# Three masked attention stages with fused scores, a halved first exponential, half tiles at the front and late outputs

## What was changed

Scores: one operation makes `y = max(s2, -s1) - nbias`, and the reduce makes `t` from `y` and a quarter of `s2row`, with its minimum as the bias of the exponential; the shift and its two tiny operations go. The first halves of `y` for tiles 0 and 1 are made before `s2row` is whole. The quarter row is made half by VectorE, half by ScalarE. The reciprocal of tile t-1 stands between the two operations of tile t. The first exponential is made in two halves, with two partial denominators that VectorE adds. Tiles 0 to 2 are turned, evacuated and weighed by halves in all three stages, tiles 3 to 7 are evacuated whole. Products go to four PSUM banks in turn, outputs are made four tiles behind, and outputs 4 to 6 after the last evacuation. TensorE turns the next layer's first pair only when six outputs are made. In the third stage, `H` of pair 0 is made earlier, GpSimd adds tiles 1, 3 and 5, and VectorE's last steps stand in another order. The filler transposes behind tile 0 go. `H` has two columns fewer.

```diff
+HALVED = 3
+ACC_RING = 4
...
+    def scalar_quarter(self, act):
+        act.wait_ge(self.s2_made, PAIRS)
+        act.activation(self.m["s2quarter"][:, HALF:N], self.s2row[:, HALF:N], ACT.Copy, scale=0.25).then_inc(self.quarter_made, 1)
+    def vector_steep(self, dve, t, cols=slice(0, N)):
+        dve.scalar_tensor_tensor(out=self.m["y"][:, t % 2, cols], in0=self.s2row[:, cols],
+                                 scalar=self.H[:, t, MINUS_S1:MINUS_S1 + 1], in1=self.nbias[:, t, cols],
+                                 op0=ALU.max, op1=ALU.subtract).then_inc(self.steep_made, 1)
+    def vector_early(self, dve):
+        half = slice(0, HALF)
+        dve.wait_ge(self.s2_made, PAIRS // 2)
+        dve.wait_ge(self.H_made, 1)
+        dve.wait_ge(self.w["nbias_made"], NT)
+        self.vector_steep(dve, 0, half)
+        dve.tensor_scalar(self.m["s2quarter"][:, half], self.s2row[:, half], 0.25, None,
+                          ALU.mult).then_inc(self.quarter_made, 1)
+        self.vector_steep(dve, 1, half)
+    def vector_scores(self, dve, t):
         if t == 0:
             dve.wait_ge(self.s2_made, PAIRS)
-            dve.wait_ge(self.w["nbias_made"], NT)
         if t >= 2:
             dve.wait_ge(self.t_made, t - 1)
...
-    def vector_shift(self, dve, t):
...
-        one = slice(t, t + 1)
-        if t >= 2:
-            dve.wait_ge(self.pr_made, t - 1)
-        dve.scalar_tensor_tensor(out=self.m["t"][:, t % 2, :], in0=self.s2row[:],
-                                 scalar=self.H[:, t, MINUS_S1:MINUS_S1 + 1], in1=self.m["y"][:, t % 2, :],
-                                 op0=ALU.max, op1=ALU.add).then_inc(self.t_made, 1)
-        dve.wait_ge(self.below_made, t + 1)
...
+        if t >= 1:
+            self.vector_rden(dve, t - 1)
+        dve.wait_ge(self.steep_made, t + 3)
+        dve.tensor_tensor_reduce(self.m["t"][:, t % 2, :], self.m["y"][:, t % 2, :], self.m["s2quarter"][:], -STEEP, HIGHEST,
+                                 ALU.add, ALU.min, self.minus_max[:, t:t + 1]).then_inc(self.t_made, 1)
     def vector_rden(self, dve, t):
-        dve.wait_ge(self.pr_made, t + 1)
+        dve.wait_ge(self.pr_made, t + 2)
+        if t == 0:
+            dve.tensor_tensor(self.den[:, 0:1], self.first_den[:, 0:1], self.first_den[:, 1:2],
+                              ALU.add).then_inc(self.den_added, 1)
+            dve.wait_ge(self.den_added, 1)
...
     def vector_hand(self, dve):
+        self.vector_early(dve)
         for t in range(NT):
-            self.vector_max(dve, t)
-            self.vector_shift(dve, t)
             self.vector_scores(dve, t)
-            if t >= 1:
-                self.vector_rden(dve, t - 1)
         for t in range(NT - 2):
-            if t == NT - 3:
+            if t == HALF_TILES - 1:
                 self.vector_rden(dve, NT - 1)
             self.vector_cut(dve, t)
-        for t in range(3):
-            self.vector_finish(dve, t)
-        self.vector_cut(dve, NT - 2)
-        for t in range(3, NT - 1):
-            self.vector_finish(dve, t)
-        self.vector_cut(dve, NT - 1)
-        self.vector_finish(dve, NT - 1)
...
+    @staticmethod
+    def parts(t):
+        return t + 1 + min(t + 1, HALVED) if t >= 0 else 0
+    def scalar_exp(self, act, t):
         m = self.m
         act.wait_ge(self.t_made, t + 1)
-        act.wait_ge(self.shift_made, t + 1)
         if t >= 3:
-            act.wait_ge(self.turn_done, turns * (t - 2))
-        act.activation(m["pr"][:, t % 3, :], m["t"][:, t % 2, :], ACT.Exp, bias=self.shift[:, t:t + 1], scale=STEEP,
+            act.wait_ge(self.turn_done, self.parts(t - 3))
+        if t == 0:
+            for c in range(2):
+                cols = slice(c * HALF, (c + 1) * HALF)
+                act.activation(m["pr"][:, 0, cols], m["t"][:, 0, cols], ACT.Exp, bias=self.minus_max[:, 0:1], scale=-1.0,
+                               accum_out=self.first_den[:, c:c + 1]).then_inc(self.pr_made, 1)
+            return
+        act.activation(m["pr"][:, t % 3, :], m["t"][:, t % 2, :], ACT.Exp, bias=self.minus_max[:, t:t + 1], scale=-1.0,
...
+    def scalar_stage(self, act):
         for t in range(NT):
             self.scalar_exp(act, t)
-            if t >= 1:
+            if 1 <= t <= HALVED:
+                self.scalar_evacuate_half(act, t - 1, 1)
+            elif t > HALVED:
                 self.scalar_evacuate(act, t - 1)
-            if t >= 2:
-                self.scalar_outs(act, t - 2)
+            if t < HALVED:
+                self.scalar_evacuate_half(act, t, 0)
+            if t >= ACC_RING:
+                self.scalar_outs(act, t - ACC_RING)
         self.scalar_evacuate(act, NT - 1)
+    def scalar_hand(self, act):
+        self.scalar_stage(act)
+        for t in range(ACC_RING, NT - 2):
+            self.scalar_outs(act, t)
         for t in range(3):
             self.scalar_exp2(act, t)
...
-        for t in range(NT + 7):
...
+        self.scalar_stage(act)
+        for t in range(ACC_RING, NT - 1):
+            self.scalar_outs(act, t)
+        early(NT)
+        self.scalar_outs(act, NT - 1)
+        early(NT + 1)
...
-        pe.wait_ge(self.pr_made, t + 1)
         if t == 0:
             pe.wait_ge(self.H_made, PAIRS)
...
-        last.then_inc(self.turn_done, 1)
+        for c in range(2):
+            pe.wait_ge(self.pr_made, t + 2 if t > 0 or c == 1 else 1)
+            if t >= 2:
+                pe.wait_ge(self.prT_made, self.parts(t - 3) + c + 1 if t - 2 < HALVED else self.parts(t - 2))
+            for j in range(c * HALF_TILES, (c + 1) * HALF_TILES):
+                last = pe.transpose(self.turned(t)[:, j * P:(j + 1) * P], self.m["pr"][:, t % 3, j * P:(j + 1) * P],
+                                    self.w["ident"])
+            if t < HALVED or c == 1:
+                last.then_inc(self.turn_done, 1)
...
+        pe.wait_ge(self.prT_made, self.parts(t - 1) + c + 1 if t < HALVED else self.parts(t))
+        if c == 0 and t >= ACC_RING:
+            pe.wait_ge(self.out_made, t - ACC_RING + 1)
+        if c == 0 and t in (2, 3) and self.rows_made is not None:
+            pe.wait_ge(self.rows_made, t - 1)
         for j in range(c * HALF_TILES, (c + 1) * HALF_TILES):
             last = pe.matmul(self.acc(t), self.m["prT"][:, t % 2, j * P:(j + 1) * P], self.H[:, j, 0:F],
                              start=(j == 0), stop=(j == NT - 1))
         if c == 1:
             last.then_inc(self.weighed, 1)
-    def tensor_halves(self, pe, early, late):
+    def tensor_weigh(self, pe, t):
+        for c in range(2):
+            self.tensor_weigh_half(pe, t, c)
+    def tensor(self, pe, early, late):
         self.tensor_warm(pe)
         for t in range(NT):
-            self.tensor_turned_halves(pe, t)
-            if t >= 1:
+            self.tensor_turned(pe, t)
+            if 1 <= t <= HALVED:
                 self.tensor_weigh_half(pe, t - 1, 1)
-            self.tensor_weigh_half(pe, t, 0)
+            elif t > HALVED:
+                self.tensor_weigh(pe, t - 1)
+            if t < HALVED:
+                self.tensor_weigh_half(pe, t, 0)
         early(NT)
-        self.tensor_weigh_half(pe, NT - 1, 1)
...
         self.scalar_o2T(act, 3)
         hand.scalar_hand_s2(act, 0)
+        hand.scalar_hand_H(act, 0)
         hand.scalar_hand_s2(act, 1)
         self.scalar_o2T(act, 4)
         hand.scalar_hand_s2(act, 2)
         hand.scalar_hand_s2(act, 3)
-        for p in range(PAIRS):
+        hand.scalar_quarter(act)
+        for p in range(1, PAIRS):
             hand.scalar_hand_H(act, p)
         for k in range(2):
...
         hand.tensor_hand_s2(pe, 0, 1)
+        pe.wait_ge(self.v_made, 8)
+        hand.tensor_hand_H(pe, 0)
         self.tensor_gT(pe, NT - 1)
-        pe.wait_ge(self.v_made, 6)
-        hand.tensor_hand_s2(pe, 1, 4)
+        hand.tensor_hand_s2(pe, 1, 2)
         self.tensor_mlp2(pe, 4)
-        hand.tensor_hand_s2(pe, 2, 2)
-        pe.wait_ge(self.v_made, 8)
+        hand.tensor_hand_s2(pe, 2, 4)
         hand.tensor_hand_s2(pe, 3, 5)
-        hand.tensor_hand_H(pe, 0)
         pe.wait_ge(hand.s2_made, 3)
         hand.tensor_hand_H(pe, 1)
...
...
+                if t == NT - 3:
+                    hand.gpsimd_sum(pool, 1)
+                if t == NT - 2:
+                    hand.gpsimd_sum(pool, 3)
+                    hand.gpsimd_sum(pool, 5)
...
+                        pe.wait_ge(gat1.out_made, NT - 2)
                         nxt.tensor_turn(pe, 0)
...
+                    pe.wait_ge(gat2.out_made, NT - 2)
                     fc.tensor_turn(pe, 0)
...
             gat1.tensor(pe, gat_early(gat2), gat_late(gat2))
-            gat2.tensor_halves(pe, fc_early, fc_late)
```

More of the change, by code:

```diff
@@ L47 @@
 GATS = 3
-HAND_S2 = ((7, 0, 2), (1, 4, 7), (7, 2, 4), (2, 7, 8))
+HAND_S2 = ((7, 0, 2), (1, 2, 4), (7, 4, 7), (2, 7, 8))
 HAND_H_BANKS = (3, 7, 1, 2)
@@ L55 @@
 LOWEST = -3.0e38
+HIGHEST = 3.0e38
 CLIP = 10.0
@@ L58 @@
 SCORE_SCALE = 1.0 / math.sqrt(D)
-S1, MINUS_S1, STEEP_S1 = F, F + 1, F + 2
```

(128 more changed lines are left out.)

49 lines of the change are left out of this document (15 added, 34 removed).

## The program it belongs to

```python
# x: (8, 1024, 128); adj: (1024, 1024), 0 or 1
h = relu(layernorm(x))
Wh = h @ W                                # 128 x 128
e = leaky_relu((Wh @ a[:128]) + (Wh @ a[128:]).T, 0.2)   # 1024 x 1024
e = where(adj > 0, e, -inf)
out = softmax(e, axis=-1) @ Wh
x = x + elu(out)                          # stage 1; stage 2 (gat2): x + out
# fourth layer: h -> relu(h @ w1 + b1) -> unmasked attention, elu, + residual
#   -> o2 = relu(... @ w2 + b2)
#   -> g = masked attention of o2, x = x + relu(elu(elu(g)) + o2)
```

## The kernel as it stood

| what | value |
|---|---|
| median of 3 runs | 243.76 us (243.71 to 243.86) |
| the profiled execution's own time | 243.94 us |
| its span, slowest core | 242.1 us (241.5 to 242.1) |
| TensorE busy | 219.4 us (91%) |
| VectorE busy | 190.3 us (79%) |
| ScalarE busy | 163.4 us (67%) |
| GpSimd busy | 26.1 us (11%) |
| granted TensorE clock | 0.998 on core 0, 0.993 to 0.999 over all |
| L319 VectorE reduce, 128 x 1024, mean of one | 1209 ns |
| L335 VectorE `t`, 128 x 1024, mean of one | 1277 ns |
| L475 ScalarE exponential, 128 x 1024, mean of one | 1149 ns |
| L482 ScalarE evacuation, 128 x 1024, mean of one | 1008 ns |

### Its profile

The page is one execution under the profiler, slowest core; times in us unless marked ns, Lnnn a source line. Parts: engine busy times, 40 slices in busy tenths (PEclk is TensorE's granted clock), DMA queues, the critical chain, the costliest instruction groups (busy, mean ns, idle before and its releaser), DMA issues.

```text
span 242.1 us, 4750 instructions; the slowest of 8 cores (241.5 to 242.1 us)
## 1 busy us (share of the span) xinstructions
PE 219.4 (91%) x1706; PEld 168.7 (70%) x1706; DVE 190.3 (79%) x492; ACT 163.4 (67%) x297; POOL 26.1 (11%) x58
## 2 busy tenths in 40 slices
PE   6798999989889898789997799999999999889990
PEld 6543432435354596589995599988888888679990
DVE  2599898999999797699995999970696634599955
ACT  2248999678888566569975588965404324779992
POOL 1510026000001023000031000130000000000050
PEclk9999999999999999999999999999999999999999
DMA  5897354100034300000000000000000000000002
GB/s 130 244 320 265 109 173 133 44 3 0 3 106 145 100 3 0 0 3 0 3 3 1 0 3 0 3 1 0 4 0 0 0 3 0 0 1 3 0 3 87
DMA packets 4759, 11.46 MB, mean 47 GB/s; under 512 B 384, under 2 KB 2432, under 8 KB 4608
## 3 DMA queue, kind: packets, MB, share of 16 engines
q1 hardware_dynamic: 4736, 11.16, 15.2%
HBM read 10.63 MB, written 0.52 MB: 46 GB/s over the span
## 4 chain that ended last, share of the span: by engine, by line
PE 47%; DVE 25%; issue 14%; ACT 9%; DMA 2%; POOL 1%; DVEq 0%; ACTq 0%; POOLq 0%; SPq 0%
PE psum L933 11%; DVE gat_y L319 7%; PE psum L614 6%; PE psum L1258 5%; PE psum L1286 3%; PE psum L1281 3%; PE psum L605 3%; PE psum L766 3%; ACT att_wt L1343 3%; DVE att_wt L1456 2%; DVE ln_stats L118 2%; DMA x<-in_x 2%; PE psum L728 2%; DVE gat_t L335 2%; PE psum L1173 1%
## 5 line engine op out<-in xcount | busy, mean ns | idle before, releaser
L1456 DVE SCALAR_TENSOR_TENSOR att_wt<-att_wt,clip_high 128x1024 f32<-128x1024 f32 x32 | 37.9, 1225 | 2.7 <-ACT att_wt L1343 2.7
L1343 ACT ACTIVATE att_wt<-psum,bounds 128x1024 f32<-128x1024 f32 x32 | 33.9, 1113 | 6.4 <-PE psum L1258 6.4
L933 PE MATMUL psum<-fc_H,clip_high 128*128 128x257 f32 x128 | 29.4, 380 | 0.0
L933 PEld LDWEIGHTS psum<-fc_H,clip_high 128*128 128x128 f32 x128 | 23.7, 190 | 3.2 <-issue 0.2
L319 DVE CUSTOM_DVE_ANT_0 gat_y<-gat_s2row,nbias 128x1024 f32<-128x1024 f32 x16 | 19.3, 1209 | 4.2 <-ACT gat_s2row L300 4.2
L475 ACT ACTIVATE gat_pr<-gat_t,gat_shift 128x1024 f32<-128x1024 f32 x16 | 18.4, 1149 | 5.8 <-DVE gat_shift L339 5.7
L335 DVE SCALAR_TENSOR_TENSOR gat_t<-gat_s2row,gat_H,gat_y 128x1024 f32<-128x1024 f32 x16 | 20.4, 1277 | 0.0
L1258 PE MATMUL psum<-att_qT,att_kT 32*128 32x256 f32 (+1 forms) x192 | 18.3, 480 | 1.8 <-ACT att_wt L1343 1.7
L139 POOL TENSOR_TENSOR ln_rstd<-ln_var_eps,minus_half 128x2 f32<-128x2 f32 (+1 forms) x13 | 10.2, 788 | 83.3 <-DVE ln_var_eps L126 83.3
L567 PE MATMUL psum<-ident,gat_pr 128*128 128x128 f32 x128 | 16.8, 274 | 1.9 <-ACT gat_pr L475 1.9
L879 ACT ACTIVATE fc_ev<-psum,fc_rden 128x256 f32<-128x256 f32 x8 | 3.8, 474 | 20.3 <-DVE fc_rden L827 20.3
(11 more groups left out here) (178 smaller groups left out, 434.7 us busy)
## 6 DMA issues: line engine op xcount, KB each, us to landing
adj<-in_adjT SPq DMA_DIRECT2D x8, 512.0 KB, 7.8
adj<-in_adj SPq DMA_DIRECT2D x8, 512.0 KB, 4.0
later<-in_later SPq DMA_DIRECT2D x1, 1421.5 KB, 14.5
x<-in_x SPq DMA_DIRECT2D x2, 256.0 KB, 3.9
out_x<-x SPq DMA_DIRECT2D x4, 128.0 KB, 1.8
first<-in_first SPq DMA_DIRECT2D x1, 257.0 KB, 4.4
```

The lines of the kernel that those rows point to most:

```text
L933: last = pe.matmul(self.acc(t), self.prT[:, j, t * P:(t + 1) * P], self.H[:, j, 2:W2 + 3], start=(j == 0), stop=(j == NT - 1))
L1343: act.activation(self.wt[:, u % WT_RING, 2 * p:2 * p + 2, :], self.scores[:, 2 * p:2 * p + 2, :], ACT.Exp, bias=self.w["minus_clip"][:], s ...
L1456: dve.scalar_tensor_tensor(out=wt, in0=wt, scalar=LOWEST_WEIGHT, in1=high, op0=ALU.max, op1=ALU.min).then_inc(self.wt_made, 1)
```

## A guess before measuring

In the masked stages TensorE, VectorE and ScalarE were taken as paced alike, so only stage ends could pay. Losses of 0.65 + 0.5 + 1.1 = 2.2 us, allowing for slack, gave 245.7 us, range 243.6 to 247.2.

## On the chip

Slower: a run takes 0.61% more time than it did.

The changed kernel takes 245.43 us (median of 4 runs, 245.15 to 245.54) against 243.75 us before (243.71 to 243.86). The ratio is 1.0061, 95% interval 1.0048 to 1.0073: slower by 1.7 us. The profiled execution took 245.54 us; its cores spanned 242.6 to 243.8 us at granted clocks of 0.993 to 0.999, as before, so the clock has no part in it. In some executions of several of the kernels here the cores of one die run at a lower granted clock (0.88) and the kernel takes 262 to 264 us; every time given here is a median of the other executions.

The account below looks back on a forecast made before the run.

Parts of the forecast that it names:

- some slack that no row stood for: Over the whole kernel: an allowance, its size not given, between the 2.2 us sum of losses and the 245.7 us forecast.
- In the steady part a lighter VectorE brings nothing: Masked stages: TensorE, VectorE and ScalarE are paced alike, exponentials 2.66 us apart, so only the ends of a stage can pay.
- one loop of about 2.67 us: Masked stages: exponential 1.15, its accumulator, reciprocal, reduce 1.21 and handoffs form a loop, no faster than today's 2.66 us.
- Two half exponentials and the sum of their denominators: Front of a stage: they cost 0.4 us, leaving the second exponential 0.25 to 0.3 us sooner in the first two stages.
- not 0.25 to 0.3: Front of the first two stages: the second exponential was to gain 0.25 to 0.3 us.
- not 0.7: Front of a stage: early halves and the dropped shift bring the first exponential about 0.7 us forward.
- Late outputs lose 0.65 us in stage 1: End of stage 1: outputs 4 and 5, 0.61 us each, delay the next turn and eighth product, 0.6 to 0.7 us lost.
- Stage 2 loses 0.5 us with its halved last product: End of stage 2: one output instruction per tile, but the halved last product is lost, costing 0.5 us.
- Stage 3 loses 1.1 us: Stage 3: second exponential 0.9 us later, two more tail outputs 1.2 us, about 1 us recovered: 1.1 us lost.
- 1 recovered: Tail of stage 3: GpSimd's sums and the earlier last cut recover about 1 us.

## Looking back

### Why the prediction was right, and which step failed

Forecast were 245.7 us (243.6 to 247.2) and, with 0.68, a slower kernel; measured were 245.43 us. The direction came out, by causes that the forecast named. That the number is off by only 0.3 us is in part luck. Its terms were 0.65, 0.5 and 1.1 us for the three stages, less some slack that no row stood for; measured were 0.03, 0.40 and 0.89 us, 1.3 us in all, and where the other 0.4 us lies isn't shown. The largest single cost was not priced where it lies.

The main cause is the place of the reciprocal. VectorE takes its instructions in order, and the reciprocal of tile t-1, which needs exponential t-1, was put ahead of the reduce of tile t, which doesn't. So the reduce of tile 1 starts at 103.18 although its input is complete at 101.98, and the second exponential starts 0.96 us later than it could in each of three stages. With the reciprocal moved behind the reduce, and all else as changed, the kernel took 242.67 us instead of 245.43: 2.8 us (2.6 us by the three stages alone), more than the whole loss. The same order put into the kernel before cost 2.9 us (243.8 to 246.7); there it lengthens every step, exponentials being 2.78 us apart instead of 2.66, and in the changed kernel only the first. The price in both is a dependency, not work: the reciprocal itself takes 0.16 us. Set against the kernel before, the second exponential of stages 1 and 2 would start 1.09 us sooner with the reciprocal behind and starts 0.13 us sooner with it ahead; that of stage 3 would start 0.19 us sooner and starts 0.77 us later.

The Trainium skill, "VectorE: DVE Perf Modes", section "The DRAIN you can't avoid", reports on trn2 that a result read by the next operation of the same engine with no semaphore between them can be stale, and that a semaphore, one operation in between, or a setting that forces strict ordering each remove this. The kernels here have a semaphore in both orders. So the reciprocal isn't needed as a filler between the making of `y` and the reduce, and the trace shows how little it saves there. With it in between, the reduce starts 0.20 us after `y` ends (114.74 + 1.28 = 116.02, then 116.22), and exponentials are 2.60 us apart. With the reciprocal behind, the reduce starts 0.15 us after `y` ends (103.28 + 1.28 = 104.56, then 104.71), but the reciprocal then takes a place of its own, and exponentials are 2.64 us apart. That is six times 0.04 us a stage against 0.96 us once.

What the forecast said, step by step:

- In the steady part a lighter VectorE brings nothing. Right as to the end. The distance of exponentials fell from 2.66 to 2.60 us and the last exponentials of stages 1 and 2 start 0.48 and 0.84 us sooner, yet the eighth products end 0.38 and 0.37 us later.
- Reciprocal, reduce, exponential and handoffs become one loop of about 2.67 us, no faster than today. The loop was seen and is 2.60 us. **This is the step that failed**: set beside the 2.66 us of today it was taken as harmless outside stage 3. Its price is paid once, at its start, where nothing runs beside it. Read against what the front could be without it, it costs 0.96 us per stage.
- Two half exponentials and the sum of their denominators cost 0.4 us of the front. Right in mechanism; it is 0.48 us, and with the first exponential whole the kernel took 243.80 us. That the halves cost this much at the end of every stage, 1.4 us in all (1.6 us by the times), was not in the sum. The two prices overlap: 0.48 of the 0.96 us above is the length of the halves, which delays the second exponential only because the reciprocal stands ahead (4.81 us after the row with the first exponential whole, 5.29 with halves, 4.33 with halves and the reciprocal behind). The second exponential gained 0.13 us in stages 1 and 2, not 0.25 to 0.3: the first one starts 0.61 us sooner (2.21 instead of 2.82 us after the stage's score row is complete), not 0.7, less the 0.48.
- Late outputs lose 0.65 us in stage 1, because outputs 4 and 5 must be made before TensorE turns the next stage's first pair. The size is off, and the wait that ends last is another. The turn starts 0.11 us after `y` of the next layer norm, which ends 0.07 us after the sixth output (124.87 against 124.80). `y` is late by the late outputs as well: VectorE finishes tiles 2 and 3 ahead of it, and waits 0.79 us for output 3. The eighth product ends 0.38 us later. The next stage's score row, though, is complete only 0.03 us later: GpSimd picked up VectorE's last variance of the stage 0.14 us after it was ready, and in the kernel before after 0.48 us, which gave 0.34 us back. From the eighth product's end to the complete row it is 6.04 us in the kernel before and 5.69 us in the changed one. Nothing in the forecast stood for that; it is luck.
- Stage 2 loses 0.5 us with its halved last product. Measured 0.40, by this cause: the turn ahead of the eighth product starts 0.46 us sooner than before, but the whole product, 1.95 us, now follows it, where half of it, 1.06 us, used to. The late outputs have no part in it: with outputs two tiles behind stage 2 was 0.12 us slower still. Half tiles throughout weren't tried.
- Stage 3 loses 1.1 us: 0.9 at the second exponential, 1.2 by two outputs in the tail, 1 recovered. Measured 0.89 us; the second exponential starts 0.77 us later (6.19 against 5.42). With outputs two tiles behind the stage was 0.66 us shorter, and with the reciprocal moved behind the reduce as well 1.10 + 0.99 = 2.1 us shorter than in the changed kernel.

With the reciprocal behind the reduce and the outputs two tiles behind, the kernel took 240.81 us, 4.6 us under the changed kernel. The change holds parts worth 3.2 us against the kernel before (some 0.3 us of them is that delay of GpSimd, gone from stage 1), which two decisions on order take back, and more.

### What to carry to other kernels

On an engine that works in order, a small operation that waits for another engine delays all behind it by that engine's latency; put it behind the big operation that the other engine waits for, even if a hidden read-after-write gap then shows. A loop across engines that is no longer than today's step is not free: price its first turn, where nothing overlaps, and compare with what the stage could do without it. Work deferred past the last tile ends up on the path unless the engine that does it has nothing else to do there, and undoing one of two such costs shows less than it is worth while the other still hides it.

### What the runs showed that was not expected

The cores agree to 0.06 us from a stage's start to its end. Differences of 0.1 us per stage can be read from single traces, although the times of whole runs scatter by 0.15 to 0.6 us.

GpSimd makes 13 reciprocal roots of variances. Twelve of them start 0.14 to 0.16 us after VectorE's result, and one starts 0.48 to 0.50 us after it, on all 8 cores of every kernel here. In the kernel before, and in its variant with the reciprocal ahead, it is the last one of stage 1. In the changed kernel and its four variants it is the third one at the end of stage 2. The slow one in the kernel before, and then in the changed kernel:

```profile
128.58 0.17 DVE L126 TENSOR_SCALAR ln_var_eps<-ln_mean_var 128x2 f32<-128x2 f32 x1
...
129.24 0.70 POOL L139 TENSOR_TENSOR ln_rstd<-ln_var_eps,minus_half 128x2 f32<-128x2 f32 x1 [2.42 <-DVE ln_var_eps L126]
```

```profile
159.08 0.17 DVE L129 TENSOR_SCALAR ln_var_eps<-ln_mean_var 128x2 f32<-128x2 f32 x1
...
159.73 0.77 POOL L142 TENSOR_TENSOR ln_rstd<-ln_var_eps,minus_half 128x2 f32<-128x2 f32 x1 [1.44 <-DVE ln_var_eps L129]
```

So the delay did not go, it moved. In stage 1 it shows in full: from the end of the eighth product to the next row complete it is 6.04 and 6.06 us in the two kernels that have it there, and 5.69 to 5.71 us in the other five. In stage 2 of the changed kernel the third row is 0.40 us later and the eighth product 0.37 us, so little of it can show there. Nothing runs on GpSimd in the meantime. The cause stays open.

The half-width exponential takes 0.72 us and the full one 1.15, the half-width `y` 0.75 and the full one 1.28: a halved operation costs 0.2 to 0.3 us more in all, and it pays only if something really starts on the first half.
